# Expert layer: 16 tiles of 512 places and three of 256, with the lower product two units behind the upper products

**Profile.** The page is one execution under the profiler, slowest core; times in us unless marked ns, Lnnn a source line. Parts: engine busy times, 40 slices in busy tenths (PEclk is TensorE's granted clock), DMA queues, the critical chain, the costliest instruction groups (busy, mean ns, idle before and its releaser), DMA issues. The chain is left out here.

```text
span 2622.4 us, 46014 instructions
## 1 busy us (share of the span) xinstructions
PE 2294.9 (88%) x15521; PEld 1556.4 (59%) x15589; DVE 1876.8 (72%) x3594; ACT 1498.4 (57%) x2725; POOL 933.3 (36%) x1035
## 2 busy tenths in 40 slices
PE   2899999999996785999999687899997599999997
PEld 1677777777775453333333243555554488888886
DVE  7877888787774885888888476677774556666664
ACT  3777677777773342777777321566664444545453
POOL 3555455555543113011111111223334235445453
PEclk8999999999998997899999788899998699999999
DMA  7444344444442785333332033322220434544442
GB/s 178 101 89 101 89 96 95 98 93 97 89 90 67 242 254 175 105 115 98 98 98 72 23 96 96 85 70 70 78 70 26 141 126 145 149 141 150 147 146 48
DMA packets 215448, 284.95 MB, mean 109 GB/s; under 512 B 49439, under 2 KB 127520, under 8 KB 215232
## 3 DMA queue, kind: packets, MB, share of 16 engines
q1 hardware_dynamic: 198816, 247.45, 33.8%
q0 software_dynamic: 15936, 34.14, 5.3%
q10 hardware_dynamic: 480, 0.59, 0.1%
HBM read 156.15 MB, written 64.55 MB: 84 GB/s over the span
## 5 line engine op out<-in xcount | busy, mean ns | idle before, releaser
L386 POOL TENSOR_SCALAR l_row_probs<-l_row_probs,l_sums_inv 128x384 f32<-128x384 f32 (+2 forms) x384 | 364.2, 963 | 389.6 <-DVE l_sums_inv L509 389.6
L1146 DVE TENSOR_REDUCE l_maxes<-l_ps 128x2 fp32r<-128x1024 f32 x256 | 311.3, 1222 | 70.2 <-PE l_ps L1024 60.4
L1199 ACT ACTIVATE l_probs<-l_ps 128x1024 f32<-128x1024 f32 x256 | 258.0, 1022 | 92.3 <-PE l_ps L1063 91.9
L604 ACT ACTIVATE l_row_probs<-l_ps,l_minus_max 128x512 f32<-128x512 f32 (+3 forms) x512 | 262.9, 537 | 12.5 <-DVE l_minus_max L492 12.4
L1146 DVE TENSOR_REDUCE sa_maxes<-sa_ps 128x2 fp32r<-128x1024 f32 (+3 forms) x256 | 204.0, 821 | 85.7 <-PE sa_ps L1032 85.6
L492 DVE TENSOR_REDUCE l_minus_max<-l_ps 128x1 f32<-128x512 f32 (+3 forms) x512 | 218.1, 485 | 47.1 <-PE l_ps L742 47.0
L1199 ACT ACTIVATE sa_probs<-sa_ps 128x1024 f32<-128x1024 f32 (+1 forms) x192 | 165.8, 878 | 83.0 <-PE sa_ps L1072 83.0
L738 PE MATMUL l_ps<-l_K,l_Q 128*128 128x256 f32 (+2 forms) x512 | 204.6, 400 | 0.2 <-ACT l_row_probs L604 0.2
L756 PE MATMUL l_ps<-ident,l_row_probs 128*128 128x128 f32 x1280 | 165.0, 276 | 7.4 <-POOL l_row_probs L386 3.9
L740 PE MATMUL l_ps<-l_K,l_Q_hi 128*128 128x256 f32 (+2 forms) x512 | 166.8, 326 | 0.0
L629 ACT ACTIVATE l_probs<-l_ps 128x1024 f32<-128x1024 f32 x128 | 132.5, 1035 | 57.2 <-PE l_ps L756 57.2
(11 more groups left out here) (370 smaller groups left out, 5736.1 us busy)
## 6 DMA issues: line engine op xcount, KB each, us to landing
ex_raw<-in_L_ffn_w_dram SPq DMA_DIRECT2D x171, 256.0 KB, 3.5
l_K<-l_K_hi SPq DMA_DIRECT2D x256, 128.0 KB, 2.3
l_Q<-l_Q_hi SPq DMA_DIRECT2D x128, 128.0 KB, 2.3
l_Q<-l_Q_lo SPq DMA_DIRECT2D x128, 128.0 KB, 2.3
l_QS<-l_q SPq DMA_DIRECT2D x192, 64.0 KB, 2.2
sa_QS<-sa_q SPq DMA_DIRECT2D x192, 64.0 KB, 2.3
l_KS<-l_k SPq DMA_DIRECT2D x186, 64.0 KB, 2.2
l_v<-kv_V SPq DMA_DIRECT2D x8, 1024.0 KB, 6.6
```

Of the source, the lines that this page charges most:

```text
L386: pool.tensor_scalar(part, part, sums_inv[:, n % 2, qt:qt + 1], None, ALU.mult).then_inc(scaled, 1)
L604: act.activation(row_probs[:, n % 2, to:to + w], ps[:, at:at + w], ACT.Exp, bias=minus_max[:, n % 2, qt:qt + 1], accum_out=sums[:, n % 2, ...
L1146: dve.tensor_reduce(self.maxes[:, n % 3, slot:slot + HALF + 1:HALF], ps[:, to:to + 2 * BANK].rearrange("p (e m) -> p e m", e=2)[:, :, off: ...
L1199: act.activation(self.probs[:, n % 4, :, to:to + w], ps[:, at:at + 2 * BANK].rearrange("p (e m) -> p e m", e=2)[:, :, 0:w], ACT.Exp, scale ...
```

**Starting point.**

| what | value |
|---|---|
| median of three runs | 2631.96 us |
| the profiled execution | 2624.02 us, span 2622.4 us |
| mean granted TensorE clock | 0.947 |
| PE / DVE / ACT / POOL busy | 88% / 72% / 57% / 36% |
| 2000 to 2100 us: PE busy, clock | 47.89 us of 100, 0.66 |
| 2200 to 2300 us: PE, DVE, ACT busy, clock | 98.94, 64.29, 50.18 us of 100, 1.00 |
| low part of h, DVE L2690, 128x512 | 693 ns each |
| h, DVE L2685, 128x512 | 686 ns each |
| high part of h, ACT L2623, 128x512 | 632 ns each |
| silu, ACT L2617, 128x512 | 599 ns each |
| high part of the weights, ACT L2598, 128x768 | 835 ns each |
| gathers of rows, POOL L2491 | 1062 ns each |

**Reference program.**

```python
def _moe(x, gate, w1, w2, w3):            # DIM 256, HIDDEN 768, 4 experts, TOP_K 2
    xf = x.reshape(-1, D)
    probs = jax.nn.softmax(xf @ gate, axis=-1)
    w, idx = jax.lax.top_k(probs, TOP_K)
    w = w / jnp.sum(w, axis=-1, keepdims=True)
    oh = jax.nn.one_hot(idx, N_EXPERTS, dtype=xf.dtype)
    comb = jnp.einsum('nk,nke->ne', w, oh)
    out = jnp.zeros_like(xf)
    for e in range(N_EXPERTS):
        h = jax.nn.silu(xf @ w1[e]) * (xf @ w3[e])
        out = out + comb[:, e:e + 1] * (h @ w2[e])
    return out.reshape(B, S, D)
...
x = x + _moe(_rmsnorm(x, g2), gate, w1, w2, w3)
```

**Change tried.** The list now has 16 tiles of 512 places and three of 256. An expert whose part ends with at most 256 pairs over takes a tile of 256 for them. In time, the three small tiles stand first, in the middle and last. VectorE's slot computation has 17 more small steps, which count halves, find each small tile's expert and move places. The lower product runs two units behind the upper products instead of one, with the parts of h in three places; the weights are split five units ahead instead of six; the sums of the tile before are added in a tile's second unit. Two transposed batches of the router no longer wait for the load of the gate's weights.

```diff
 class Routing:
-    ROWS = 512
+    ROWS, HALF = 512, 256
     RT = ROWS // P
-    SLOT_TILES = 2 * B * S // ROWS + 3
-    COLS = SLOT_TILES * RT
+    WHOLE = 2 * B * S // ROWS
+    SLOT_TILES = WHOLE + 3
+    COLS = WHOLE * RT + 3 * HALF // P
+    ORDER = [WHOLE, *range(WHOLE // 2), WHOLE + 1, *range(WHOLE // 2, WHOLE), WHOLE + 2]
+    @classmethod
+    def tiles_of(cls, j):
+        return cls.RT if cls.ORDER[j] < cls.WHOLE else cls.HALF // P
+    @classmethod
+    def column_of(cls, j):
+        k = cls.ORDER[j]
+        return cls.RT * k if k < cls.WHOLE else cls.RT * cls.WHOLE + (k - cls.WHOLE) * cls.HALF // P
+    @classmethod
+    def tiles_before(cls, j):
+        return sum(cls.tiles_of(i) for i in range(j))
+    @classmethod
+    def tiles_like(cls, j):
+        return sum(cls.tiles_of(i) for i in range(j % 2, j + 1, 2))
...
     def pe_logits(...):
+            if i == 1:
+                pe.wait_ge(wg_ld, 32)
             if i:
                 gate(i - 1)
...
     def dve_slots(...):
-        step(dve.tensor_reduce(self.tiles[:, 0, 2:], self.over[:, :, :], AX, ALU.add))
+        step(dve.tensor_reduce(self.halves[:, :], self.over[:, :, :], AX, ALU.add))
+        step(dve.tensor_reduce(self.tiles[:, 0, 0, 2:], self.over[:, :, 1::2], AX, ALU.add))
+        step(dve.tensor_scalar(self.turn[:, :], self.tile_no[:, self.WHOLE:], -1.0, float(self.WHOLE + 2), ALU.mult, ALU.add))
         step.wait()
+        step(dve.scalar_tensor_tensor(out=self.tiles[:, 0, 1, 2:], in0=self.tiles[:, 0, 0, 2:], scalar=-2.0,
+                                      in1=self.halves[:, :], op0=ALU.mult, op1=ALU.add))
...
 def phase_experts(...):
-    AHEAD = 6
+    AHEAD, LAG = 5, 2
-        h_hi, h_lo = sb("h_hi", [P, 2, ROWS], F32R), sb("h_lo", [P, 2, ROWS], F32R)
+        h_hi, h_lo = (sb(n, [P, LAG + 1, ROWS], F32R) for n in ("h_hi", "h_lo"))
...
-            pe.wait_ge(small_ld, 32)
-            route.pe_logits(pe, XP, ident, wg)
+            route.pe_logits(pe, XP, ident, wg, small_ld)
...
             def up(m):
-                    dst = ps[:, base + 512 * (m % 2):base + 512 * (m % 2) + ROWS]
+                    dst = ps[:, base + 512 * (m % 2):base + 512 * (m % 2) + P * tiles_of(j)]
-                                       x[:, j % 2, c * ROWS:(c + 1) * ROWS], start=(k == 0), stop=(k == len(passes) - 1))
+                                       x[:, j % 2, c * ROWS:c * ROWS + P * tiles_of(j)], start=(k == 0), stop=(k == len(passes) - 1))
             def down(m):
                 if n == 0 and j >= 1:
-                    pe.wait_ge(added, RT * j)
-                for t in range(RT):
+                    pe.wait_ge(added, tiles_before(j))
+                for t in range(tiles_of(j)):
...
             turn(0)
-            up(0)
-            for m in range(1, UNITS):
+            for m in range(LAG):
+                up(m)
+            for m in range(LAG, UNITS):
                 up(m)
                 if m % HC == 2 and m // HC + 1 < Routing.SLOT_TILES:
                     turn(m // HC + 1)
-                down(m - 1)
-            down(UNITS - 1)
+                down(m - LAG)
+            for m in range(UNITS - LAG, UNITS):
+                down(m)
...
         # scalar: silu, high part of h, high part of x likewise on P * tiles_of(j) columns
-                if m >= 2:
-                    act.wait_ge(down_done, m - 1)
-                    act.wait_ge(h_lo_ready, m - 1)
-                act.activation(h_hi[:, m % 2, :], h[:, m % 2, :], ACT.Copy).then_inc(h_hi_ready, 1)
+                if m > LAG:
+                    act.wait_ge(down_done, m - LAG)
+                    act.wait_ge(h_lo_ready, m - LAG)
+                act.activation(h_hi[:, m % (LAG + 1), 0:P * tiles_of(j)], h[:, m % 2, 0:P * tiles_of(j)], ACT.Copy).then_inc(h_hi_ready, 1)
...
         # vector: h, low part of h, low part of x likewise
-                if n == 0 and j >= 1:
+                if n == 1 and j >= 1:
                     add_tile(j - 1)
```

More of the change, by code:

```diff
@@ L2149, in __init__ @@
         self.run = sb("run", [P, 2, G // 2 + G, E])
-        self.MOST = B * S // self.ROWS
+        self.MOST = B * S // self.HALF
         self.at_tile, self.over = sb("at_tile", [P, self.MOST]), sb("over", [P, E, self.MOST])
-        self.tiles = sb("tiles", [P, 3, 2 + E])
+        self.tiles = sb("tiles", [P, 3, 2, 2 + E])
         self.tile_no, self.past = sb("tile_no", [P, self.SLOT_TILES]), sb("past", [P, self.SLOT_TILES, E - 1])
@@ L2155, in __init__ @@
         self.four, self.is_expert = sb("four", [P, E]), sb("is_expert", [P, self.SLOT_TILES, E])
-        self.pos, self.far = sb("pos", [P, G, E]), sb("far", [P, G, E])
+        self.halves, self.turn = sb("halves", [P, E]), sb("turn", [P, 3])
+        self.before_half, self.no_half = sb("before_half", [P, 3, E]), sb("no_half", [P, 3])
+        self.rows_whole, self.base = sb("rows_whole", [P, E]), sb("base", [P, E])
+        self.fourth, self.shift = sb("fourth", [P, E]), sb("shift", [P, E])
+        self.pos, self.far, self.odd = (sb(n, [P, G, E]) for n in ("pos", "far", "odd"))
         self.slot, self.slot_no = sb("slot", [P, G, 2]), sb("slot_no", [P, G, 2], I32)
@@ L2188, in pool_tables @@
         pool.memset(self.run[:, :, :, :], 0.0).then_inc(built, 1)
-        pool.memset(self.tiles[:, :, :], 0.0).then_inc(built, 1)
+        pool.memset(self.tiles[:, :, :, :], 0.0).then_inc(built, 1)
         pool.memset(self.better[:, :, :, :], 0.0).then_inc(built, 1)
@@ L2197, in pool_tables @@
         n = 8
-        for dst, count, step in ((self.lanes, P, 1), (self.columns, self.COLS, 1), (self.at_tile, self.MOST, self.ROWS),
+        for dst, count, step in ((self.lanes, P, 1), (self.columns, self.COLS, 1), (self.at_tile, self.MOST, self.HALF),
                                  (self.tile_no, self.SLOT_TILES, 1), (self.four, self.E, 1)):
@@ L2216, in dve_norm, with pe_logits @@
             norm.scale(dve, XP, g, self.scaled)
-    def pe_logits(self, pe, XP, ident, wg):
+    def pe_logits(self, pe, XP, ident, wg, wg_ld):
         def gate(i):
@@ L2323, in dve_slots @@
         step.wait()
-        step(dve.tensor_reduce(self.tiles[:, 0, 2:], self.over[:, :, :], AX, ALU.add))
+        step(dve.tensor_reduce(self.halves[:, :], self.over[:, :, :], AX, ALU.add))
+        step(dve.tensor_reduce(self.tiles[:, 0, 0, 2:], self.over[:, :, 1::2], AX, ALU.add))
+        step(dve.tensor_scalar(self.turn[:, :], self.tile_no[:, self.WHOLE:], -1.0, float(self.WHOLE + 2), ALU.mult, ALU.add))
         step.wait()
-        step(dve.tensor_tensor(self.tiles[:, 1, 2:], self.tiles[:, 0, 2:], self.tiles[:, 0, 1:1 + E], ALU.add))
+        step(dve.scalar_tensor_tensor(out=self.tiles[:, 0, 1, 2:], in0=self.tiles[:, 0, 0, 2:], scalar=-2.0,
+                                      in1=self.halves[:, :], op0=ALU.mult, op1=ALU.add))
@@ L2327, in dve_slots @@
+        step(dve.tensor_scalar(self.tile_no[:, :], self.tile_no[:, :], float(self.WHOLE), None, ALU.min))
         step.wait()
-        step(dve.tensor_tensor(self.tiles[:, 2, 2:], self.tiles[:, 1, 2:], self.tiles[:, 1, 0:E], ALU.add))
+        step(dve.tensor_tensor(self.tiles[:, 1, :, 2:], self.tiles[:, 0, :, 2:], self.tiles[:, 0, :, 1:1 + E], ALU.add))
         step.wait()
-        first = self.tiles[:, 2, 1:1 + E]
+        step(dve.tensor_tensor(self.tiles[:, 2, :, 2:], self.tiles[:, 1, :, 2:], self.tiles[:, 1, :, 0:E], ALU.add))
@@ L2331, in dve_slots @@
+        step.wait()
+        first, halves_before, halves_to = self.tiles[:, 2, 0, 1:1 + E], self.tiles[:, 2, 1, 1:1 + E], self.tiles[:, 2, 1, 2:2 + E]
+        ranks = self.ps[:, self.RANK:self.RANK + n].rearrange("p (g e) -> p g e", e=E)
         step(dve.tensor_tensor(self.past[:, :, :], self.tile_no[:, :].unsqueeze(2).to_broadcast([P, self.SLOT_TILES, E - 1]),
                                first[:, 1:E].unsqueeze(1).to_broadcast([P, self.SLOT_TILES, E - 1]), ALU.is_ge))
-        step(dve.scalar_tensor_tensor(out=self.pos[:, :, :], in0=first.unsqueeze(1).to_broadcast([P, G, E]),
-                                      scalar=float(self.ROWS), in1=self.run[:, src, pad - 1:pad - 1 + G, :],
-                                      op0=ALU.mult, op1=ALU.add))
+        step(dve.tensor_tensor(self.before_half[:, :, :], self.turn[:, :].unsqueeze(2).to_broadcast([P, 3, E]),
+                               halves_to.unsqueeze(1).to_broadcast([P, 3, E]), ALU.is_ge))
@@ L2336, in dve_slots @@
+        step(dve.tensor_scalar(self.rows_whole[:, :], self.tiles[:, 0, 0, 2:], float(self.ROWS), None, ALU.mult))
+        step(dve.tensor_scalar(self.base[:, :], first, float(self.ROWS), None, ALU.mult))
+        step(dve.tensor_scalar(self.fourth[:, :], halves_before, 3.0, None, ALU.is_ge))
+        step(dve.tensor_tensor(self.pos[:, :, :], self.run[:, src, pad - 1:pad - 1 + G, :], ranks, ALU.add))
         step.wait()
         step(dve.tensor_reduce(self.expert[:, :], self.past[:, :, :], AX, ALU.add))
```

(86 more changed lines are left out.)

**After the run.** The edit saved 1.7% of the run time.

The changed kernel took 2585.94 us, the median of four runs (2583.41 to 2588.27); the kernel before took 2631.48 us beside it. The ratio is 0.9827, 95% interval 0.981 to 0.9844: 45.5 us less. The profiled execution took 2587.05 us.

The account below looks back on a forecast made before the run. The prediction took TensorE to set the pace in the experts stage. Its terms, 35 + 9 + 3 + 2.5 + 2.4 - 2.5, made about 49.5 us saved, giving 2582 us, with a range of 2573 to 2592 us.

Parts of the forecast that it names:

- Halved columns halve TensorE's time: Experts stage, three of 19 tiles: half-width matmuls start 0.117 us apart instead of 0.233; 35 us saved in all.
- the other engines' loop of 2.2 us a unit: Half tiles: whole-weight splits on VectorE plus half-width h work take about 2.2 us a unit, against TensorE's 2.1 us.
- The lower product two units behind hides the sum: Tile borders in the experts stage: the sum ends under an upper product, saving 18 times 0.5 us, 9 us.
- The last tile: End of the experts stage: halving this tile saves 13 us; two sums and two stores fewer save about 3 us.
- The router: Before the experts: transposes ahead of the gate's load save 2.4 us; 17 small VectorE slot-computation steps add about 2.5 us.
- Two gathers instead of four ahead of the first tile: Start of the experts stage: the first tile waits for two gathers instead of four, saving about 2.5 us.
- The strongest case against: Half tiles starve and lose the clock, 20 us at each of three places: 2642 us; chance of over 0.2% slower 0.01.

**Why the prediction was right, and what it missed.**

The kernel became 45.5 us faster (2631.48 to 2585.94 us). The main cause is the smaller amount of matmul work: before, TensorE was busy 99 us of every 100 in the experts stage, and three of its 19 tiles are now half as wide. With the small tiles but the old distance between upper and lower products the kernel took 2593.57 us, 37.1 us less than the kernel before beside it; with 19 whole tiles and only the new distance 2616.92 us, 13.7 us less. (The two do not add up exactly. From the last output projection to the end they save 35.9 and 13.2 us in the traces, both together 45.2. Of the 3.9 us too many 1.8 are the wait for the first gathered rows, which either shortens by 2.2 to 2.3 us and both together by 2.7; the rest lies in the tiles.)

The forecast was 2582 us and the time 2586 us, but part of this nearness is luck: the sum left out a loss of 6.4 us and small gains of some 2 us, and within the small tiles two errors cancelled.

- *Halved columns halve TensorE's time, 35 us for three tiles.* Right. From the first upper product to the last tile's first sum the stage became 44.4 us shorter (508.77 to 464.36 us). The 18 tile borders gave 0.52 us each of that, 9.4 us; the three small tiles 35.0 us, where half of three whole tiles of 26.08 us would be 39.1. But the shares were 13.8, 12.0 and 9.2 us for the first, the middle and the last tile, against 10.5, 11.5 and 13 us in the forecast. A matmul of 256 columns started 0.117 us behind the one before, one of 512 columns 0.233 us, both at a granted clock of 1.00 (2.4 GHz). The Trainium skill, in "TensorE: Matmul & The Clock Gate", section "Back-to-back issue gap", gives N / 2.4 + 2.5 ns at full clock as the gap of isolated matmuls, which is an estimate of 109 ns and 216 ns here, and about 131 ns as measured for 512 columns in a stream of weight loads and matmuls. The trace is such a stream; it lies 8% above the first and far above the second, and the measurement decides.
- *In a small tile the other engines' loop of 2.2 us a unit sets the pace, so it costs more than half.* The size was about right, the reason not. The middle one and its border cost 14.1 us of TensorE's time (222.73 less eight times 26.08), against 26.08 us for a whole one, half of which would be 13.0 us. The loop through both splits of a weight piece did take longer than forecast, 2.51 us a unit, and a VectorE operation of 256 columns took 0.426 us instead of 0.35 (0.695 us for 512). The Trainium skill, in "VectorE: DVE Perf Modes", section "The TRN2 errata — SBUF-src ops pay a fixed extra latency per instruction", has (N + 151) / 0.96 ns for a float32 tensor_tensor: 691 ns for 512 columns and, as an estimate by it, 424 ns for 256, and the trace agrees. But TensorE did not stand idle inside the middle small tile; the loop cost it only 0.6 us behind the tile, at the high part of the next tile's rows (behind the first small tile it stood idle for 1.05 us). With the low part split a unit later the kernel took 2584.85 us, the same within its spread.
- *The lower product two units behind hides the sum: 18 borders, 9 us.* Right. A tile's period fell from 26.60 to 26.08 us. Back at a distance of one, with the small tiles kept, the waits for the sum returned at all 18 borders and the time rose by 7.6 us.
- *The last tile: 13 us, and about 3 us in sums and stores.* The last tile gave 9.7 us with its border, a step that was mis-sized. At its start it now pays for two whole lower products of the tile before instead of one (1.4 us). Inside it TensorE still waited 0.7 us for VectorE's sum and 0.5 us for the low part of h (1.5 us in the kernel before). At its end VectorE waited 2.94 us for the gather of the old sums, which GpSimd issues only after the stores of the tile before have landed; 1.9 us of that lie behind the last matmul. The first tile gave 3.3 us more than forecast, 1.4 us of it for the mirror reason: a lower product has moved out of its stretch. The stores gave 2.6 us.
- *The router: 2.4 us off, 2.5 us on.* Both right: from the last output projection to the copy of the logits 2.7 us less, slot computation 2.5 us more. Twenty small VectorE steps put into the kernel before made the same stretch 1.4 us longer. The changed kernel has 19 more (the forecast counted 17), with five more waits between them and three more of the wide ones (0.28 against 0.16 us); what of the other 1.1 us belongs to which was not separated.
- *Two gathers instead of four ahead of the first tile, 2.5 us.* Right: from the first gather to the first transposes 11.68 us passed before and 8.96 us now, 2.7 us less. With two gathers and still six weight pieces split ahead it was 9.41 us. But it is not the only way: with four gathers and five weight pieces split ahead it fell to 9.48 us.
- *Not in the sum at all: 6.4 us at the very end.* From the end of the last store's issue to the end of the span 4.86 us passed before and 11.24 us now. Nearly all of the difference is one instruction, the DRAIN that closes GpSimd's part of the stage: 2.68 us before, 8.72 us now. The stretch was 11.2, 11.2, 11.6 and 10.9 us in four other variants with the small tiles (distance of one; low part of the weights a unit later; a whole tile last; 18 more instructions on GpSimd), with a DRAIN of 8.72 to 8.89 us, and 4.86 and 4.83 us in two variants without them (distance of two; 20 more steps on VectorE), with a DRAIN of 2.68 us. So neither the small last tile nor the distance sets it, and neither 18 instructions more on GpSimd nor 20 more on VectorE move it. What goes with it in all eight traces is the number of indirect transfers that GpSimd issued: 228 where the DRAIN is short and 210 where it is long. No run varies that number alone, so the cause stays open.

With this loss the sum of 49.5 us becomes 43.1 us, and the traces differ by 45.2 us. The 2 us between are small gains at the start that the sum did not have (0.6 us in marks and lists, 1.1 us from the first transposes to the first upper product) and 0.4 us in the tiles.

The strongest case against, that the small tiles starve and each costs more than a whole one, did not come: the granted clock stayed 1.00 through the middle small tile, and TensorE was busy 16.65 of 17 us there (2328 to 2345 us). How it could have come was seen when two small tiles were put next to each other: GpSimd's round of stores and gathers was then longer than the tile, TensorE waited 4.2 us for rows, and the kernel took 2590.02 us.

**What to carry to other kernels.**

When an engine is full, padding is the first place to look: price the padded share in that engine's own starts, and price the other engines' fixed part at the smaller size from a fit through two sizes (0.16 us stayed of a 0.69 us operation here), before taking half. Spread the short pieces out, since work that is issued once a tile on another engine (stores, waits for their landing, gathers) must fit into each of them, and one at the very end exposes its own loads. Ask also whether the slower engines have room to fall behind: here their loop was longer than TensorE's unit, and TensorE lost only 0.6 us at the middle small tile. Compare traces from a mark just ahead of the change, and read the stretch behind the last busy instruction too: 6.4 us were lost there against 45.5 us gained in all. And compare a forecast term by term, since a sum can agree while its terms do not.

**What the runs showed of the hardware.**

- The stretch between the last store and the end of the span has two values, 4.8 to 4.9 us and 10.9 to 11.6 us, and the difference is GpSimd's closing DRAIN: 2.68 us in the three programs with 228 indirect transfers, 8.72 to 8.89 us in the five with 210. Whether the number of transfers is the cause was not tested.
- TensorE could transpose the first gathered rows sooner when one weight piece less was split ahead: 9.48 us instead of 11.68 us from the first gather to the first transposes, with the same gathers (in a kernel that also has the lower product two units behind).
- An indirect store or gather of 128 rows holds GpSimd for about 1.0 us and 0.3 us lie between two, and a gather that must see a store's data waits some 1.7 to 2.9 us more for its landing (1.72 us in the last tile of both kernels, 2.79 us between the two small tiles side by side).
